# Graph attention, 8 batches of 2048 nodes: the maxima are turned on VectorE instead of TensorE

**Profiler page.** One profiled execution on the slowest core, in us unless ns is written; L12 is line 12 of the kernel. 1 busy time (PEld: TensorE's weight loads), 2 busy tenths in 40 slices (PEclk: granted clock), 3 DMA queues, 4 the chain that ended last, 5 costly groups with the idle time before them and its releaser, 6 DMA issues.

```text
span 4339.3 us, 90126 instructions
## 1 busy us (share of the span) xinstructions
PE 4208.1 (97%) x26960; PEld 1153.9 (27%) x26960; DVE 3624.3 (84%) x3587; ACT 2713.5 (63%) x4805; POOL 3841.3 (89%) x2217
## 2 busy tenths in 40 slices
PE   8987999999999999999999999999999999999997
PEld 5641222222222222222222222222222222222221
DVE  5568888888888888888888888888888888888882
ACT  3434666666666666666666666666666666666664
POOL 1005999999999999999999999999999999999997
PEclk9997999999999999999999999999999999999999
DMA  6785333543346333443336333543336333453310
GB/s 210 241 245 87 63 66 75 97 86 66 56 86 108 66 66 76 94 91 57 65 80 116 66 66 70 100 82 62 62 79 118 71 60 67 96 94 59 67 44 24
DMA packets 1442741, 377.98 MB, mean 87 GB/s; under 512 B 1275216, under 2 KB 1415632, under 8 KB 1442256
## 3 DMA queue, kind: packets, MB, share of 16 engines
q1 hardware_dynamic: 1442256, 372.09, 41.8%
HBM read 286.39 MB, written 67.63 MB: 82 GB/s over the span
## 4 chain that ended last, share of the span: by engine, by line
PE 87%; DVE 8%; issue 2%; POOL 1%; ACT 1%; DMA 1%; SPq 0%; DVEq 0%; ACTq 0%; POOLq 0%
PE ps L651 38%; PE ps L589 23%; PE ps L575 17%; PE ps L533 6%; DVE mpart L816 5%; PE ps L604 3%; DVE pw L801 1%; POOL pw L931 1%; PE ps L524 1%; PE ps L598 0%; POOL pw L935 0%; ACT ps L710 0%; DVE stats L850 0%; DVE y L848 0%; SPq L346 0%
## 5 line engine op out<-in xcount | busy, mean ns | idle before, releaser
L931 POOL TENSOR_TENSOR pw<-pw,adjT 128x1024 f32<-128x1024 f32 x1024 | 2433.5, 2376 | 470.3 <-ACT pw L715 466.7
L816 DVE TENSOR_REDUCE mpart<-ps 128x4 f32<-128x2048 f32 x1024 | 2345.6, 2291 | 431.5 <-PE ps L575 417.5
L715 ACT ACTIVATE pw<-ps 128x512 f32<-128x512 f32 x3072 | 1716.3, 595 | 1278.1 <-PE ps L589 1273.7
L651 PE MATMUL ps<-pw,vmain 128*33 128x512 f32 x8192 | 1960.5, 599 | 5.3 <-POOL pw L931 4.8
L935 POOL TENSOR_TENSOR pw<-pw,adjT 128x512 f32<-128x512 f32 x1024 | 1321.2, 1290 | 0.0
L589 PE MATMUL ps<-qst,kmain 98*128 98x512 f16 x4096 | 1263.2, 385 | 19.9 <-issue 10.1
L575 PE MATMUL ps<-knat,qnat 32*128 32x512 f16 x12288 | 859.5, 382 | 44.2 <-DVE mpart L816 39.1
L801 DVE TENSOR_TENSOR pw<-ps,adjT 128x512 f32<-128x512 f32 x1024 | 697.2, 681 | 56.3 <-ACT ps L710 56.3
L651 PEld LDWEIGHTS ps<-pw,vmain 128*33 128x33 f32 x8192 | 389.9, 110 | 1078.1 <-issue 843.1
L710 ACT ACTIVATE ps<-ps 128x512 f32<-128x512 f32 x1024 | 606.0, 592 | 60.1 <-PE ps L589 60.1
L589 PEld LDWEIGHTS ps<-qst,kmain 98*128 98x128 f16 x4096 | 255.7, 97 | 1325.7 <-issue 1269.5
(11 more groups left out here) (39 smaller groups left out, 639.7 us busy)
## 6 DMA issues: line engine op xcount, KB each, us to landing
adj_nat<-in_adj SPq DMA_DIRECT2D x2048, 64.0 KB, 2.2
qk_parts<-adjT SPq DMA_DIRECT2D x128, 256.0 KB, 2.5
qst<-qk_parts SPq DMA_DIRECT2D x192, 128.0 KB, 2.8
kmain<-qk_parts SPq DMA_DIRECT2D x48, 512.0 KB, 8.6
adjT<-in_x SPq DMA_DIRECT2D x32, 512.0 KB, 4.4
v_rows<-adjT SPq DMA_DIRECT2D x32, 512.0 KB, 3.2
knat<-qk_parts SPq DMA_DIRECT2D x32, 512.0 KB, 4.3
qnat<-qk_parts SPq DMA_DIRECT2D x128, 128.0 KB, 2.7
```

Of the source, the lines that this page charges most:

```text
L651: mm = nc.tensor.matmul(pvd[h * 64:h * 64 + VW, :], vmain[:, g, 2 * w + x // 2, 2 * s + h, :], pw[:, i % RB, x, :], start=(w == 0 and x < ...
L715: nc.scalar.activation(pw[:, i % RB, x, :], bank, ACT.Exp, scale=SCALE).then_inc(exp_b, 1)
L816: nc.vector.tensor_reduce(mpart[:, k % 2, :, t, kc], banks, AX_X, ALU.max).then_inc(max_red, 1)
L931: nc.gpsimd.tensor_tensor(slot[:, 0:2], slot[:, 0:2], adjT[:, c % 2, 2 * w, :].unsqueeze(1).to_broadcast([P, 2, QC]), ALU.mult).then_inc(m ...
```

**Starting point.**

| what | value |
|---|---|
| time, median of 3 runs | 4345.03 us (4343.62 to 4347.4) |
| the profiled execution | 4341.1 us, its span 4339.3 us |
| granted clock, mean | 0.989 |
| TensorE busy | 4208.1 us (97%) |
| GpSimd busy | 3841.3 us (89%) |
| VectorE busy | 3624.3 us (84%) |
| ScalarE busy | 2713.5 us (63%) |
| chain that ended last | PE 87%, DVE 8%, issue 2% |

**Computes.**

```python
# x [8, 2048, 256], adjacency [8, 2048, 2048], 8 heads of 32
q, k, v = (split_heads(x @ W.T) for W in (Wq, Wk, Wv))
scores = einsum('bhqd,bhkd->bhqk', q, k) / sqrt(32)
scores = scores + log(adjacency + 1e-06)[:, None]
attn = softmax(scores, axis=-1)
out = einsum('bhqk,bhkd->bhqd', attn, v) @ Wo.T + bo
return layernorm(x + out)
```

**Change tried.**

`m16` (128 queries x 16 columns of head and query tile) is split into its high and low half while the queries are still on the partitions, into `mparts` of 128 x 2 x 16 half-precision numbers. One VectorE transpose turns that 128x32 tile in blocks of 32x32, so that partition 32 i + 16 r + n holds half r of column n for the queries 32 i to 32 i + 31 of a tile. Four transfers, one for each i, place them in the two rows of `qst`. The turning on TensorE, its place in the ring and its semaphore are gone. On VectorE the three new operations stand where the two old ones stood, and again before the first scores.

```diff
--- before.py
+++ after.py
@@ -109,8 +109,7 @@
 
     j, u = divmod(i, 2 * NW)
     tiles = [] if last and i + LB >= NBLK else [("s", i + LB, x) for x in range(4)]
-    max_t = [("max_t", j + 1)] if has_max_t(j, u, last) else []
-    return (tiles[:2] + max_t + [("max",)] + tiles[2:3] + extra_items(j, u, first, last) + tiles[3:] + [("pvd",)])
+    return tiles[:2] + [("max",)] + tiles[2:3] + extra_items(j, u, first, last) + tiles[3:] + [("pvd",)]
 
 
 def tail_items():
@@ -118,7 +117,7 @@
 
 
 def prologue_ring_items():
-    return [("max_t", 0)] + [("s", i, x) for i in range(LB) for x in range(4)]
+    return [("s", i, x) for i in range(LB) for x in range(4)]
 
 
 RING = 3
@@ -187,7 +186,8 @@
         pw = sb("pw", [P, RB, 4, QC], F32)
         mpart = sb("mpart", [P, 2, 4, QT, N // 512], F32)
         m16 = sb("m16", [P, 4 * QT], F32)
-        mrow = sb("mrow", [4 * QT, 2, P], F16)
+        mparts = sb("mparts", [P, 2, 4 * QT], F16)
+        mrow = sb("mrow", [P, 32], F16)
         pvd_s = sb("pvd_s", [P, 2, QC], F32)
         rin = sb("rin", [P, 2, 8], F32)
         rout = sb("rout", [P, 2, 8], F32)
@@ -250,7 +250,7 @@
         rden_in = [sem("rden_in0"), sem("rden_in1")]
         attn_done = sem("attn_done")
         max_mm = sem("max_mm"); max_red = sem("max_red")
-        m_ready = sem("m_ready"); maxt_mm = sem("maxt_mm"); mhi = sem("mhi"); maxt_cp = sem("maxt_cp")
+        m_ready = sem("m_ready"); mhi = sem("mhi"); mlo = sem("mlo"); maxt_cp = sem("maxt_cp")
         eps_done = sem("eps_done"); adjt_cp = sem("adjt_cp")
         proj_mm = sem("proj_mm"); y_done = sem("y_done")
         xb_done = sem("xb_done")
@@ -288,8 +288,6 @@
                 if x == 3:
                     return mul_a, LEAD + NBLK * b + i + 1
                 return exp_b, 3 * (NBLK * b + i) + x + 1
-            if kind == "max_t":
-                return maxt_cp, NPASS * b + k + 1
             return y_done, LEAD + (NC * b + k) * QT + item[2] + 1
 
 
@@ -348,9 +346,9 @@
 
             def place_maxima(b, j):
                 sp.wait_ge(maxt_cp, NPASS * b + j + 1)
-                for r in range(2):
-                    sp.dma_start(qst[KROWS + r:KROWS + r + 1, j % 2], mrow[:, r, :]
-                                 ).then_inc(mrow_in[j % 2], 16)
+                for i in range(4):
+                    sp.dma_start(qst[KROWS:SROWS, j % 2].rearrange("r h (t q) -> r (h t) q", t=QT)[:, :, i * 32:(i + 1) * 32],
+                                 mrow[i * 32:(i + 1) * 32, :]).then_inc(mrow_in[j % 2], 16)
 
             def store(b, c):
                 sp.wait_ge(ln_done, LEAD + NC * b + c + 1)
@@ -503,7 +501,7 @@
 
         @block.tensor
         def _(pe):
-            for done in (v_ps, maxt_mm):
+            for done in (v_ps,):
                 pe.sem_inc(done, LEAD)
             pe.wait_ge(const_ready, 2)
             pe.wait_ge(w_ready, 64)
@@ -582,7 +580,7 @@
                 j, s, w = block_of(i)
                 g, kt, h = j % HG, 2 * w + x // 2, 2 * s + x % 2
                 if s == 0 and w == 0 and x == 0:
-                    pe.wait_ge(mrow_in[j % 2], 32 * (NPASS // 2 * b + j // 2 + 1))
+                    pe.wait_ge(mrow_in[j % 2], 64 * (NPASS // 2 * b + j // 2 + 1))
                     pe.wait_ge(q_ready[j % 2], 48 * (NPASS // 2 * b + j // 2 + 1))
                     if j % NPASS < HG:
                         pe.wait_ge(k_ready[g], 48 * (b + 1 + j // NPASS))
@@ -593,9 +591,6 @@
                 kind, k = item[0], item[1]
                 if kind == "s":
                     score(b, k, item[2], bank)
-                elif kind == "max_t":
-                    pe.wait_ge(m_ready, NPASS * b + k + 1)
-                    nc.tensor.transpose(bank[0:4 * QT, 0:P], m16[:, :], ident[:, :]).then_inc(maxt_mm, 1)
                 else:
                     t = item[2]
                     if t == 0:
@@ -816,9 +811,21 @@
                 nc.vector.tensor_reduce(mpart[:, k % 2, :, t, kc], banks, AX_X, ALU.max).then_inc(max_red, 1)
                 if p == MAXP - 1:
                     dve.wait_ge(max_red, (J + 1) * MAXP)
-                    dve.wait_ge(maxt_mm, LEAD + J)
                     nc.vector.tensor_reduce(m16[:, :], mpart[:, k % 2].rearrange("p h t k -> p (h t) k"),
                                             AX_X, ALU.max).then_inc(m_ready, 1)
+
+            def turn_maxima(b, k):
+
+                J = NPASS * b + k
+                dve.wait_ge(m_ready, J + 1)
+                nc.vector.tensor_scalar(mparts[:, 0, :], m16[:, :], -1.0, None, ALU.mult).then_inc(mhi, 1)
+                dve.wait_ge(mhi, J + 1)
+                nc.vector.scalar_tensor_tensor(mparts[:, 1, :], m16[:, :], -1.0, mparts[:, 0, :],
+                                               ALU.mult, ALU.subtract).then_inc(mlo, 1)
+                dve.wait_ge(mlo, J + 1)
+                if not isinstance(b, int) or b > 0 or k > 0:
+                    dve.wait_ge(mrow_in[(k - 1) % 2], 64 * (NPASS // 2 * b + (k - 1) // 2 + 1))
+                nc.vector.transpose(mrow[:, :], mparts[:, :, :].rearrange("p r n -> p (r n)")).then_inc(maxt_cp, 1)
 
             def reciprocal_out(b, j, s):
                 J = NPASS * b + j
@@ -831,16 +838,7 @@
                 kind, k = item[0], item[1]
                 J = NPASS * b + k
                 C = NC * b + k
-                if kind == "max_t":
-                    dve.wait_ge(maxt_mm, LEAD + J + 1)
-                    if not isinstance(b, int) or b > 0 or k > 0:
-                        dve.wait_ge(mrow_in[(k - 1) % 2], 32 * (NPASS // 2 * b + (k - 1) // 2 + 1))
-                    nc.vector.tensor_scalar(mrow[:, 0, :], bank[0:4 * QT, 0:P], -1.0, None, ALU.mult
-                                            ).then_inc(mhi, 1)
-                    dve.wait_ge(mhi, J + 1)
-                    nc.vector.scalar_tensor_tensor(mrow[:, 1, :], bank[0:4 * QT, 0:P], -1.0, mrow[:, 0, :],
-                                                   ALU.mult, ALU.subtract).then_inc(maxt_cp, 1)
-                elif kind == "proj":
+                if kind == "proj":
                     t = item[2]
                     if t == 0:
                         dve.wait_ge(xb_done, C + 1)
@@ -869,10 +867,9 @@
                 max_out(0, k, p, prologue_mx(n))
                 if n < KT:
                     turn_adj(0, 0, n)
+            turn_maxima(0, 0)
             for item in prologue_ring_items():
-                if item[0] == "max_t":
-                    ring_out(item, ps[:, prologue_ring()[item], :], 0)
-                elif item[2] == 3:
+                if item[2] == 3:
                     weights_a(0, item[1], ps[:, prologue_ring()[item], :])
 
             def attend_batch(b, first, last):
@@ -882,8 +879,7 @@
                     u = NW * s + w
                     unit = max_unit(j, u, last)
                     if has_max_t(j, u, last):
-                        item = ("max_t", j + 1)
-                        ring_out(item, ps[:, banks[item], :], b)
+                        turn_maxima(b, j + 1)
                     kt = adj_turn(j, u, last)
                     if kt:
                         turn_adj(b, *kt)
```

**Forecast.** The prediction took TensorE to set the pace in the steady part: 4345 us, less 47 us for the turning removed from 63 passes, plus 1 us for the first pass's transfers, gave 4299 us, range 4291 to 4320.

**Outcome.** The kernel now needs 6.1% more time.

The kernel became slower: 4607.61 us (median of 4 runs, 4604.80 to 4611.97) against 4344.32 us before (4342.10 to 4347.40), a ratio of 1.0607 with a 95% interval of 1.0593 to 1.0620. That is 263 us more, where 46 us less had been forecast. The profiled execution has a span of 4606.6 us and a mean granted clock of 0.959 (before: 4339.3 us and 0.989).

A forecast was written before the change was run, and what follows sets the result against it.

The forecast's parts named there:

- TensorE sets the pace: Steady part: TensorE goes from one group of maxima products to the next in 3.68 us without a gap.
- the turning costs it 0.75 us in 63 passes: TensorE's turning block takes 4.43 us, not 3.68: 0.45 us idle, 0.27 us turning product; removal saves up to 47 us.
- 47 less 1: Whole kernel: 47 us saved by removing the turning from TensorE, 1 us added once for the first pass's transfers.
- the 1 us counted for the four transfers of the first pass: First pass: four transfers stand in its way instead of two, put at 1 us once.
- VectorE makes the halves in about 0.6 us: VectorE before the next large reduction: three small operations, estimated 0.6 us with waits, from 0.16 us for 128x4 elements.
- a held-up operation was the way to the other side: VectorE's half-precision operations held by GpSimd's 2.38 us products, 2 us a pass: 16 us slower, 4361 us; chance of slower 0.03.
- the delay on VectorE would be absorbed: VectorE's large reduction comes 0.1 to 0.2 us late, absorbed since TensorE needs it only a block later.
- GpSimd keeps up with shorter passes: GpSimd, idle 1.9 us a pass before its large product, still keeps up on average when passes get 0.75 us shorter.

**Why the prediction was wrong.**

**The cause.** The change made the loss by the two small VectorE operations that it moved from PSUM operands to SBUF operands, not by moving the turning. Wherever GpSimd was multiplying when VectorE's multiplication of 128x16 numbers from SBUF to SBUF began, that multiplication ended just after the end of one of GpSimd's products (0.02 to 0.04 us after it), and it could pass over several of them: in 31 of 64 passes it took 7.6 to 8.2 us instead of 0.16 us. Added alone to the kernel before, this multiplication made it 208 us slower (4550.55 us in one run, against 4342.38 us for the kernel before timed beside it). With the halves made by reductions instead, and everything else of the change kept, the kernel took 4291.04 us.

**That TensorE sets the pace and that the turning costs it 0.75 us in 63 passes: right.** With the halves made by reductions, the block of the turning took 3.68 us like its neighbours, and the kernel was 51 us faster (4342.38 - 4291.04) where 47 less 1 had been counted. The remaining few microseconds were not traced, and no run shows the 1 us counted for the four transfers of the first pass by itself.

**That VectorE makes the halves in about 0.6 us: this step failed.** It was priced by the 0.16 us of a small multiplication of 128x4 numbers that the kernel before also runs from SBUF to SBUF. That price was one of moments at which GpSimd was idle: in the trace of before it was idle at all 32 of these small multiplications. GpSimd around one of them:

```profile
2037.29 1.27 POOL L935 TENSOR_TENSOR pw<-pw,adjT 128x512 f32<-128x512 f32 x1
2039.69 2.36 POOL L931 TENSOR_TENSOR pw<-pw,adjT 128x1024 f32<-128x1024 f32 x1 [1.13 <-ACT pw L715]
```

and the operation itself on VectorE:

```profile
2039.04 0.16 DVE L861 TENSOR_SCALAR mv<-mv 128x4 f32<-128x4 f32 x1
```

GpSimd had nothing from 2038.56 to 2039.69 us, and the row stands in that gap. At block 11 of the 16 blocks of a pass, where the new operations stand, GpSimd has no gap. The two operations that the change replaced stood there too. They read the turned maxima from PSUM and took 0.28 us each, in all 64 passes:

```profile
2016.78 0.28 DVE L838 TENSOR_SCALAR mrow<-ps 16x128 f16<-16x128 f32 x1 [0.54 <-PE ps L598]
2017.09 0.28 DVE L841 SCALAR_TENSOR_TENSOR mrow<-ps,mrow 16x128 f16<-16x128 f32 x1
```

and GpSimd beside them, in the same trace of before:

```profile
2014.92 2.44 POOL L931 TENSOR_TENSOR pw<-pw,adjT 128x1024 f32<-128x1024 f32 x1
2017.22 1.37 POOL L935 TENSOR_TENSOR pw<-pw,adjT 128x512 f32<-128x512 f32 x1
```

So the price of 0.16 us came from a moment when GpSimd was idle, and the 0.28 us of the busy place came from operations with only one operand in SBUF or none. One case in the trace of before pointed to the trouble: at 4256.94 us a 128x4 operation with two SBUF operands took 0.53 us instead of 0.16 us, and ended within 0.02 us of the GpSimd product that had been running.

The Trainium skill states a rule for this on its page "SBUF — State Buffer", section "Who interferes with whom": of VectorE's operations, a `tensor_scalar` that takes a two-port mode from SBUF to SBUF and any operation with two SBUF inputs use ports that GpSimd shares, the loser waits and does not slow down, and `tensor_reduce` never contends. This case agrees in who is held: the multiplication took 7.6 us and more, the operation with two SBUF inputs up to 8.7 us (once the first operation was a reduction), and the reduction that took the multiplication's place at most 161 ns. The waits ended 0.02 to 0.04 us after a GpSimd product had ended, which fits that the loser waits, and GpSimd's large products took their usual 2.34 to 2.41 us during the long waits. Whether the multiplication ran in a two-port mode, no run here shows.

**That a held-up operation was the way to the other side, with 2 us a pass and 16 us in all: right in kind, wrong in size and chance.** It had been given 3 in 100. Its 16 us come from 1 us of delay less the 0.75 us saved, in 63 passes; its words "1 us more than the 0.75 us saved" would give 63 us, and the kernel lost 263 us. Three things make it large. In the long cases the wait did not end with the GpSimd product in progress: in all 31 it ended after the fifth, when GpSimd had no next product ready. GpSimd gets there only once TensorE has stalled: TensorE needs the reduction behind the held operation, ScalarE needs TensorE's scores, and GpSimd needs ScalarE's exponents, so GpSimd works off its lead first. So the block of the stall takes 10.68 us, and with the 3.68 us of the block ahead of it that is 6.25 us more than the 4.43 + 3.68 us of before. After 6.9 us of idling TensorE's granted clock was at its lower level, 1.2 GHz, and the following block took 5.95 us instead of 3.68 us. Both over 31 passes: 31 x 6.25 = 194 us and 31 x 2.27 = 70 us, together 264 us, where 263 us more were measured.

**That the delay on VectorE would be absorbed.** This held for the 0.83 us that three small reductions and the transpose took together, and it did not hold for 1.87 us: in the other half of the passes the two halves took 0.3 and 1.2 us, 1.87 us with the transpose, and the block behind the turning took 4.43 us instead of 3.68 us. That is as much as the turning on TensorE had cost, so nearly all of those passes won nothing.

**That GpSimd keeps up with shorter passes: right.** With the halves made by reductions, GpSimd was busy 3839.3 us of a span of 4292.5 us, and the pace of the blocks stayed 3.68 us.

**What to carry to other kernels.**

Before a small operation goes to VectorE, ask from where it reads, to where it writes, and what GpSimd does at that moment; a duration in a trace is a price only for the same kind of operation, the same memories and the same neighbour at work. Where GpSimd is busy without gaps, make small SBUF to SBUF steps by reductions: here that alone separates 4291 us from 4607 us. Operations that read PSUM took their 0.28 us at the same busy place in the kernel before, and a transpose in SBUF was not held either. If a tiny operation lasts microseconds in a trace, compare its end with the ends of GpSimd's instructions, and count the clock of the block behind the stall too.

**What the runs showed of the hardware that was not expected.**

- A VectorE operation that is held by GpSimd can miss several hand-overs. The long multiplications of the change passed over the ends of four GpSimd products and ended after the fifth. Which case comes was not settled, and the time that it arrives ahead of an end does not decide it alone. In the trace of the change the multiplication got in after the current large product when it arrived 0.26 to 0.37 us before its end (31 of the 33 short cases), and in the long cases it had arrived 0.54 to 1.1 us before. But the second operation, in the same trace, got in at the next end when it had arrived 1.15 us before it. With the first operation made a reduction, the second one waited 7.4 us in all 24 passes in which it arrived 0.34 to 0.39 us before an end, and 1.34 us in some and 7.19 us in others of those in which it arrived 0.08 us before.
- VectorE's transpose of 128x32 half-precision numbers from SBUF to SBUF was never held: 211 to 214 ns in the 64 cases of the change, in 32 of which GpSimd was multiplying, and 0.21 us in all 64 cases of the kernel with reductions, in 63 of which it was.
- Making only the first of the two operations a reduction moved the wait to the second and made it worse (4646.99 us against 4607.61 us): the same wait came in 38 passes instead of 31.
